# Four layer normalisations of a graph network, handled in seven column pieces, with the centring as one matrix product

**Trace summary.** One profiled execution on the slowest core, in us unless ns is written; L12 is line 12 of the kernel. 1 busy time (PEld: TensorE's weight loads), 2 busy tenths in 40 slices (PEclk: granted clock), 3 DMA queues, 4 the chain that ended last, 5 costly groups with the idle time before them and its releaser, 6 DMA issues. The chain is left out here.

```text
span 4628.7 us, 86087 instructions
## 1 busy us (share of the span) xinstructions
PE 3516.9 (76%) x20357; PEld 1697.5 (37%) x20358; DVE 2857.5 (62%) x3797; ACT 1414.9 (31%) x1952; POOL 1073.9 (23%) x1131
## 2 busy tenths in 40 slices
PE   3566666635589978888797887499989969979984
PEld 2222222212244446666644444333322223332222
DVE  6577876727444445554202112399989969989993
ACT  1012333410022222222101111022168842218880
POOL 3666764567644402211000000100000000000000
PEclk8778987866799999999798999699989989989996
DMA  2234554544699976665482665321124341113431
GB/s 62 92 129 151 175 189 174 190 151 147 239 351 359 357 236 200 189 174 169 143 276 86 229 230 173 93 78 57 35 90 134 118 112 57 57 41 108 130 101 25
DMA packets 370114, 706.52 MB, mean 153 GB/s; under 512 B 134041, under 2 KB 221208, under 8 KB 369780
## 3 DMA queue, kind: packets, MB, share of 16 engines
q1 hardware_dynamic: 226138, 366.26, 24.6%
q10 hardware_dynamic: 118818, 287.94, 17.8%
q0 software_dynamic: 25088, 51.43, 4.3%
HBM read 459.94 MB, written 220.82 MB: 147 GB/s over the span
## 5 line engine op out<-in xcount | busy, mean ns | idle before, releaser
L672 POOL DMA_INDIRECT gat<-a_table,gidx x784 | 864.8, 1103 | 438.1 <-issue 205.3
L1430 DVE CUSTOM_DVE_ANT_0 masked<-psum,mask 128x1784 bf16<-128x1784 f32 (+1 forms) x400 | 689.5, 1784 | 96.3 <-ACT mask L988 74.5
L1519 PE MATMUL psum<-one_src,one_dst 128*128 x1968 | 475.6, 378 | 356.2 <-issue 201.5
L1466 DVE SCALAR_TENSOR_TENSOR pw<-ex,c_full 128x1564 f32<-128x1564 f32 x400 | 680.8, 1780 | 49.4 <-ACT ex L1015 30.6
L1015 ACT ACTIVATE ex<-psum 128x782 f32<-128x782 f32 x800 | 610.0, 826 | 77.6 <-PE psum L1800 58.4
L1176 DVE TENSOR_SCALAR one_src<-iota_sub,src_low 128x800 f16 x984 | 381.7, 428 | 279.5 <-issue 136.9
L1775 PE MATMUL psum<-qp,kp 96*128 96x446 bf16 (+1 forms) x1400 | 345.7, 364 | 130.6 <-DVE mx L1430 62.3
L1519 PEld LDWEIGHTS psum<-one_src,one_dst 128*128 x1968 | 198.4, 105 | 616.5 <-issue 545.0
L1571 PE MATMUL psum<-c_ring,hp 128*128 128x512 bf16 (+1 forms) x2100 | 410.0, 358 | 18.7 <-ACT y L964 12.0
L1780 PE MATMUL psum<-qp,kp 96*128 96x448 bf16 x1600 | 381.4, 362 | 0.0
L1809 PE MATMUL psum<-pw,vaug 128*32 128x391 f32 x3200 | 348.8, 508 | 30.1 <-DVE pw L1466 9.8
(11 more groups left out here) (336 smaller groups left out, 3619.4 us busy)
## 6 DMA issues: line engine op xcount, KB each, us to landing
c_ring<-ct_parts SPq DMA_DIRECT2D x125, 800.0 KB
c_full<-c_whole SPq DMA_DIRECT2D x80, 977.5 KB, 5.1
a_edges<-gat SPq DMA_DIRECT2D x196, 256.0 KB
a_in<-a_edges ACTq DMA_DIRECT2D x98, 512.0 KB
r_edges<-r ACTq DMA_DIRECT2D x98, 512.0 KB
r_in<-r_edges ACTq DMA_DIRECT2D x98, 512.0 KB, 3.7
c_whole<-c_sum ACTq DMA_DIRECT2D x100, 400.0 KB
mask<-ct_parts SPq DMA_DIRECT2D x50, 800.0 KB, 4.4
```

Source lines behind the costliest of these rows:

```text
L672: g.indirect_dma_start(gat[:, s, 2 * k * P:2 * (k + 1) * P], None, a_table, bass.IndirectOffsetOnAxis(ap=gidx[:, s, k:k + 1], axis=0)).the ...
L1430: v.tensor_tensor_reduce(out=masked[:, n % 2, 0:count * width].rearrange("p (c t) -> p c t", c=count), in0=psum[:, first * BANK:(first + c ...
L1466: v.scalar_tensor_tensor(pw[:, step_slot(k), :].rearrange("p (h t) -> p h t", h=HQ), ex[:, step_slot(k), :].rearrange("p (h t) -> p h t", ...
L1519: last = t.matmul(bank(2 * k + half, n), one_dst[:, ds(slot, 1), s, :].rearrange("p o n -> p (o n)"), one_src[:, ds(slot, 1), s, half * HA ...
```

**Old kernel.**

| what | value |
|---|---|
| time, median of 3 (lowest, highest) | 4495.02 us (4483.24, 4495.08) |
| span of the profiled execution | 4628.7 us |
| busy in it: TensorE products / VectorE / ScalarE / GpSimd | 76% / 62% / 31% / 23% |
| first normalisation, product ahead of it done to x done | 2230.0 to 2271.2 us |
| second, start of the scaling (line 1372) to x done | 2445.7 to 2496.7 us |
| third, start of the residual sum (line 1395) to x done | 2892.5 to 2933.5 us |
| fourth, product ahead of it done to x done | 4572.3 to 4613.0 us |
| residual sum over 3200 columns (lines 1361, 1377, 1395, 1484) | 3.49 to 3.55 us each |
| second layer ahead of its sum: scale 1372 / add 1374 / ReLU 954 | 3.55 / 3.49 / 2.96 us |
| VectorE copy of 128 columns out of PSUM (line 1489) | 0.23 us |

**Reference program.**

```python
def _layernorm(x, axis=-1, eps=1e-05):
    m = jnp.mean(x, axis=axis, keepdims=True)
    v = jnp.var(x, axis=axis, keepdims=True)
    return (x - m) / jnp.sqrt(v + eps)

x = _layernorm(x + _L0_gnn_ref(x, ...), axis=-1)   # edge MLP, two batch norms, sum by target
x = _layernorm(x + _L1_gnn_ref(x, ...), axis=-1)   # relu(graph conv forward + backward)
x = _layernorm(x + _L2_gnn_ref(x, ..., 4), axis=-1)  # four rounds of h + relu(tanh(delta))
x = _layernorm(x + _L3_gnn_ref(x, ...), axis=-1)   # attention over edges, 8 heads
```

**Patch.** The subtraction of the mean becomes part of the product: `centref` is the identity minus `meanf`, so the product gives y minus its mean, and VectorE copies it from PSUM into y. Centring, copy, square, variance, spreading and multiplication go by the seven chunks, each handed over with its own semaphore count; TensorE issues the variance products of chunk c-2 behind the centring product of chunk c. `norm_dve` gets a function (`give`) that makes one piece of the residual sum. The products ahead of the first and fourth normalisation signal per chunk, and the second layer's scale, add and ReLU go by chunks too. One instruction that makes `centref` is added to the preparation.

```diff
+NCH = len(CHUNKS)
+        centref = sb("centref", [P, P], f32)
+        def blocks_of(c):
+            return range(CHUNKS[c][0] // P, (CHUNKS[c][0] + CHUNKS[c][1]) // P)
 
         def norm_pe(pe):
             n = norms["pe"] = norms["pe"] + 1
-            pe.wait_ge(S["ln_dve"], 3 * n - 2)
-            for c, w in CHUNKS:
-                last = nc.tensor.matmul(psum[:, c:c + w], meanf[:, :], y[:, c:c + w], start=True, stop=True)
-            last.then_inc(S["ln_psum"], 1)
-            pe.wait_ge(S["ln_sq"], n)
-            for b in range(NB):
-                last = nc.tensor.matmul(bank(7)[:, b:b + 1], z[:, b * P:(b + 1) * P], meanf[:, 0:1],
-                                        start=True, stop=True)
-            last.then_inc(S["ln_psum"], 1)
-            pe.wait_ge(S["ln_dve"], 3 * n)
-            for b in range(NB):
-                last = nc.tensor.matmul(psum[:, b * P:(b + 1) * P], rstd[:, b:b + 1].broadcast_to([P, P]), identf[:, :],
-                                        start=True, stop=True)
-            last.then_inc(S["ln_psum"], 1)
+            given, psums, squared = (n - 1) * (2 * NCH + 1), (n - 1) * (2 * NCH + 1), (n - 1) * NCH
+            def variances(c):
+                pe.wait_ge(S["ln_sq"], squared + c + 1)
+                for b in blocks_of(c):
+                    last = nc.tensor.matmul(bank(7)[:, b:b + 1], z[:, b * P:(b + 1) * P], meanf[:, 0:1],
+                                            start=True, stop=True)
+                return last
+            for c, (at, w) in enumerate(CHUNKS):
+                pe.wait_ge(S["ln_dve"], given + c + 1)
+                nc.tensor.matmul(psum[:, at:at + w], centref[:, :], y[:, at:at + w], start=True, stop=True
+                                 ).then_inc(S["ln_psum"], 1)
+                if c >= 2:
+                    variances(c - 2)
+            variances(NCH - 2)
+            variances(NCH - 1).then_inc(S["ln_psum"], 1)
+            pe.wait_ge(S["ln_dve"], given + 2 * NCH + 1)
+            for c in range(NCH):
+                for b in blocks_of(c):
+                    last = nc.tensor.matmul(psum[:, b * P:(b + 1) * P], rstd[:, b:b + 1].broadcast_to([P, P]),
+                                            identf[:, :], start=True, stop=True)
+                last.then_inc(S["ln_psum"], 1)
 
         def norm_act(act):
-            act.wait_ge(S["ln_dve"], 3 * n - 1)
-            nc.scalar.activation(z[:, :], y[:, :], ACT.Square).then_inc(S["ln_sq"], 1)
-            act.wait_ge(S["ln_psum"], 3 * n - 1)
+            for c, (at, w) in enumerate(CHUNKS):
+                act.wait_ge(S["ln_dve"], given + NCH + c + 1)
+                nc.scalar.activation(z[:, at:at + w], y[:, at:at + w], ACT.Square).then_inc(S["ln_sq"], 1)
+            act.wait_ge(S["ln_psum"], psums + NCH + 1)
             root_act(act, rstd[:, :], bank(7, NB), eps1[:, 0:1])
 
-        def norm_dve(dve):
-            dve.sem_inc(S["ln_dve"], 1)
-            dve.wait_ge(S["ln_psum"], 3 * n - 2)
-            nc.vector.tensor_tensor(y[:, :], y[:, :], psum[:, 0:NP], ALU.subtract).then_inc(S["ln_dve"], 1)
+        def norm_dve(dve, give):
+            for c, (at, w) in enumerate(CHUNKS):
+                give(c, slice(at, at + w)).then_inc(S["ln_dve"], 1)
+            for c, (at, w) in enumerate(CHUNKS):
+                dve.wait_ge(S["ln_psum"], psums + c + 1)
+                nc.vector.tensor_copy(y[:, at:at + w], psum[:, at:at + w]).then_inc(S["ln_dve"], 1)
             root_dve(dve, rstd[:, :])
             dve.sem_inc(S["ln_dve"], 1)
-            dve.wait_ge(S["ln_psum"], 3 * n)
-            nc.vector.tensor_tensor(x[:, :], y[:, :], psum[:, 0:NP], ALU.mult).then_inc(done["dve"], 1)
+            for c, (at, w) in enumerate(CHUNKS):
+                dve.wait_ge(S["ln_psum"], psums + NCH + 2 + c)
+                last = nc.vector.tensor_tensor(x[:, at:at + w], y[:, at:at + w], psum[:, at:at + w], ALU.mult)
+            last.then_inc(done["dve"], 1)
...
# ScalarE, second layer
-            act.wait_ge(S["scales_ready"], 2)
-            a.activation(y[:, :], y[:, :], ACT.Relu, bias=vec[:, 8:9]).then_inc(S["gcn_relu"], 1)
+            for c, (at, w) in enumerate(CHUNKS):
+                act.wait_ge(S["gcn_summed"], c + 1)
+                a.activation(y[:, at:at + w], y[:, at:at + w], ACT.Relu, bias=vec[:, 8:9]).then_inc(S["gcn_relu"], 1)
...
# VectorE, end of the first layer
-            dve.wait_ge(S["sums_turned"], 1)
-            do(v.scalar_tensor_tensor(y[:, :], psum[:, 0:NP], scale_down[:, 2:3].bitcast(f32), x[:, :],
-                                      ALU.mult, ALU.add))
-            norm_dve(dve)
+            def edge_sums(c, at):
+                dve.wait_ge(S["sums_turned"], c + 1)
+                return v.scalar_tensor_tensor(y[:, at], psum[:, at], scale_down[:, 2:3].bitcast(f32), x[:, at],
+                                              ALU.mult, ALU.add)
+            norm_dve(dve, edge_sums)
# second layer
-            do(v.scalar_tensor_tensor(z[:, :], psum[:, 0:NP], scale_down[:, 0:1].bitcast(f32), dsr[:, :],
-                                      ALU.mult, ALU.mult))
-            do(v.tensor_tensor(y[:, :], y[:, :], z[:, :], ALU.add))
-            dve.sem_inc(S["scales_ready"], 1)
-            dve.wait_ge(S["gcn_relu"], 1)
-            do(v.tensor_tensor(y[:, :], y[:, :], x[:, :], ALU.add))
-            norm_dve(dve)
+            for at, w in CHUNKS:
+                do(v.scalar_tensor_tensor(z[:, at:at + w], psum[:, at:at + w], scale_down[:, 0:1].bitcast(f32),
+                                          dsr[:, at:at + w], ALU.mult, ALU.mult))
+                v.tensor_tensor(y[:, at:at + w], y[:, at:at + w], z[:, at:at + w], ALU.add
+                                ).then_inc(S["gcn_summed"], 1)
+            def gcn_and_input(c, at):
+                dve.wait_ge(S["gcn_relu"], c + 1)
+                return v.tensor_tensor(y[:, at], y[:, at], x[:, at], ALU.add)
+            norm_dve(dve, gcn_and_input)
# third and fourth layer
-            do(v.tensor_tensor(y[:, :], hT[:, :], x[:, :], ALU.add))
+                return v.tensor_tensor(y[:, at], hT[:, at], x[:, at], ALU.add)
...
-            do(v.scalar_tensor_tensor(y[:, :], psum[:, 0:NP], V["v_bo"][:, 0:1], x[:, :], ALU.add, ALU.add))
+                dve.wait_ge(S["attn_psum"], c + 2)
+                return v.scalar_tensor_tensor(y[:, at], psum[:, at], V["v_bo"][:, 0:1], x[:, at], ALU.add, ALU.add)
...
# TensorE, ahead of the first and of the fourth normalisation
-            for b in range(NB):
-                last = t.matmul(psum[:, b * P:(b + 1) * P], y[:, b * P:(b + 1) * P], identf[:, :], start=True, stop=True)
-            last.then_inc(S["sums_turned"], 1)
+            for c in range(NCH):
+                for b in blocks_of(c):
+                    last = t.matmul(psum[:, b * P:(b + 1) * P], y[:, b * P:(b + 1) * P], identf[:, :],
+                                    start=True, stop=True)
+                last.then_inc(S["sums_turned"], 1)
...
-            feature_rows(W["WoT"], y, S["attn_psum"])
+            for c, w in CHUNKS:
+                t.matmul(psum[:, c:c + w], W["WoT"][:, :], y[:, c:c + w], start=True, stop=True
+                         ).then_inc(S["attn_psum"], 1)
```

More of the change, by code:

```diff
@@ L298, in gnn @@
                  "pw_ready ab_ready slot_free evicted lo_made deg_used degs_taken  over_ready halves_psum halves_taken "
-                 "scales_ready agg_done agg_psum node_psum node_taken nd_sb gcn_relu "
+                 "scales_ready agg_done agg_psum node_psum node_taken nd_sb gcn_relu gcn_summed "
                  "weff_abs squares_ready squares_psum norms_ready map_psum map_taken delta_ready tanh_ready qk_psum "
@@ L440, in norm_act @@
         def norm_act(act):
             n = norms["act"] = norms["act"] + 1
-            act.wait_ge(S["ln_dve"], 3 * n - 1)
-            nc.scalar.activation(z[:, :], y[:, :], ACT.Square).then_inc(S["ln_sq"], 1)
-            act.wait_ge(S["ln_psum"], 3 * n - 1)
+            given, psums = (n - 1) * (2 * NCH + 1), (n - 1) * (2 * NCH + 1)
+            for c, (at, w) in enumerate(CHUNKS):
+                act.wait_ge(S["ln_dve"], given + NCH + c + 1)
+                nc.scalar.activation(z[:, at:at + w], y[:, at:at + w], ACT.Square).then_inc(S["ln_sq"], 1)
@@ L445, in norm_act @@
+            act.wait_ge(S["ln_psum"], psums + NCH + 1)
             root_act(act, rstd[:, :], bank(7, NB), eps1[:, 0:1])
-        def norm_dve(dve):
+        def norm_dve(dve, give):
             n = norms["dve"] = norms["dve"] + 1
-            dve.sem_inc(S["ln_dve"], 1)
-            dve.wait_ge(S["ln_psum"], 3 * n - 2)
-            nc.vector.tensor_tensor(y[:, :], y[:, :], psum[:, 0:NP], ALU.subtract).then_inc(S["ln_dve"], 1)
+            psums = (n - 1) * (2 * NCH + 1)
+            for c, (at, w) in enumerate(CHUNKS):
[3 more added lines that the diff above has]
+                nc.vector.tensor_copy(y[:, at:at + w], psum[:, at:at + w]).then_inc(S["ln_dve"], 1)
@@ L971, in _ @@
```

(14 more changed lines are left out.)

**Predicted.** The prediction took four normalisations between barriers, which every engine waits through, as serial time. Overlap of 53 us plus 1 us of clock in each made 57 us less: 4438 us, range 4422 to 4456.

**Outcome.** Faster: a run takes 1.8% less time than it did.

The changed kernel takes 4408.25 us (median of 4, 4404.61 to 4411.26) against 4495.05 us (4483.24 to 4499.35) beside it: a ratio of 0.9819, 95% interval 0.9803 to 0.9835, so 74 to 89 us less. The forecast was 4438 us, 4422 to 4456: the direction was right, and the gain was half as large again as the 57 us that I had counted.

A forecast was written before the change was run, and what follows sets the result against it.

The forecast's parts named there:

- 53 us of overlap: Four normalisations, steps hidden by working in pieces: 13.4 + 14.7 + 11.2 + 13.4 = 53 us saved.
- A normalisation is a serial stretch between barriers, so what it saves comes off the end: Four normalisations: every engine waits through them, so each microsecond saved there shortens the kernel; the last takes 40.8 us.
- Copies and squares hide behind TensorE: Each normalisation: centring and variance products run back to back in 18.0 us, hiding DVE copies and ACT squares, 6.5 us less.
- The multiplication overlaps the broadcasts: End of each normalisation: the final multiply overlaps the broadcasts, all but the last 128 columns, 3.2 us less.
- Residual sums and the second layer's add and ReLU: Ahead of centring: sums save 3.7 us (first, fourth), 1.5 net (second, third); second's ReLU and most of add, 3.5.
- The clock adds 1 us per normalisation: Variance products: without the gap some run at 2.4 GHz; half price would give 5.4 us, but 1 us each counted.
- Two causes were named: Variance products at 0.50: the idle 6.6 us ahead of them, or the products themselves keeping the clock at 1.2 GHz.
- The case for no change: Each normalisation: handovers of seven pieces and a clock held at 1.2 GHz eat 12 us, about 4493 us; same 0.03.

**Why the prediction missed: the overlap was sized well, the clock was not.**

The main cause of the 87 us is in two parts. The larger is overlap: while VectorE and ScalarE go through their pieces TensorE is no longer idle, which is 14.4 us on the residual sums, 26.0 us on subtraction and squares and 11.3 us on the multiplication, 52 us by the two traces. The rest is TensorE's clock: products that ran at a granted 0.50 now run at 1.00 for most of their time, 22.9 us on centring and variances, 2.9 us on the broadcasts, and 5.2 us in the products that open the three stages behind, 31 us together. The sum, 83 us, lies in the timed interval of 74 to 89 us. The forecast was 57 us less, 4438 us (4422 to 4456): 53 us of overlap and 4 us of clock.

- **A normalisation is a serial stretch between barriers, so what it saves comes off the end.** Right. The four stretches became 77.6 us shorter and the timed runs 87 us.
- **Copies and squares hide behind TensorE, 6.5 us each, 26 us.** Right: the gap was 6.5 us and is gone. With the squares in one instruction again, and the variance products behind them, the kernel took 4438.15 us, 30 us more than with pieces; 15 us of that is idle time of TensorE.
- **The multiplication overlaps the broadcasts, 3.2 us each, 12.8 us.** Nearly: 2.8 us each, 11.3 us. The last piece has 128 columns, but the 512-column piece before it is still on VectorE when the last broadcast ends, so 0.7 us stay behind. With the multiplication whole again the traced tail was 3.5 us, and the kernel took 4418.91 us (4409.93 to 4426.83).
- **Residual sums and the second layer's add and ReLU, 14 us after 1.3 us of waiting in two of the normalisations.** The total was right, 14.4 us by the traces (no run tested it alone), but partly by luck: the second normalisation gained 4.1 us where 5.0 had been counted, since its scale and add take 1.8 us longer in pieces, and the third 2.9 us where 1.5 had been counted. The waiting did not show as waiting: in both, the first centring products ran at half clock, 4.87 us and 4.34 us for three pieces instead of 2.74 us, so that the squares were there in time. It was paid as clock.
- **The clock adds 1 us per normalisation, 4 us.** This is the step that failed: inside the normalisations the clock brought 25.8 us, 6.4 us each. The variance products had run at 0.50 for all their 10.8 us behind a gap of 6.5 us. Two causes were named, the gap and the narrow products themselves, and for fear of the second nearly all the gain was left out. Narrow products do lower the clock, but only some time after they start, and the gap was the larger cause of the two.
- **The next stage.** Not in the sum, and it should have been: 5.2 us. The wait of TensorE ahead of it fell from 3.8 to 1.0 us, and the 14 products that open the third stage took 5.61 us instead of 7.29 us.
- **The case for no change** was put at 4493 us, with 12 us lost in each normalisation. Taken off the 53 us of overlap, 48 us leave 5 us, so that sum gives 4490 us. Nothing of that size was lost.

What each cause of the clock gain is worth can be read from four traces. Centring and variance products together, the gap between them not counted, took in the four normalisations

| kernel | us |
|---|---|
| before: gap of 6.5 us, variance products behind it | 72.5 |
| pieces, but squares whole: gap of 3.7 us, variance products in one block behind it | 67.1 |
| pieces, variance products in one block, no gap | 55.1 |
| kernel after: variance products among the centring products, no gap | 49.6 |

So 12.0 us come with the end of the gap and 5.5 us with the mixing, which also brings 1.9 us on the broadcasts. The first 5.4 us come with the shorter gap and with a centring that begins at 1.00 in the first and fourth normalisation: 5.54 us unmixed, against 7.2 to 7.3 us before. The timed runs agree on the gap: 4438.15 us with it and 4411.06 us without, 27 us, of which 15 us are idle time. They don't resolve the mixing, 4411.06 us against 4408.25 us, and that share rests on the traces.

That narrow products lower the clock is shown, not argued. With the variance products in one block behind the centring products, nothing idle, the clock fell to 0.50 after 2.1 us in the fourth normalisation, and 30 instructions took 6.3 us where the 20 before them took 2.1. In the old order with the gap filled by dummy products, whose results nothing reads, the variance stretch took 7.7 to 8.0 us, fast at first and slow behind, and the kernel 4472.96 us against 4487.42 us. With a bfloat16 dummy of 448 columns behind every fourth instruction the clock fell all the same. With a float32 one of 448 columns behind every eighth it did not: granted 1.00 to the end of the stretch, and broadcasts in 5.85 us instead of 8.3 us. From that run an upper estimate follows for the old order: about 5.1 us on the variances and 2.5 us on the broadcasts of one normalisation, 30 us for four, if the wide products cost nothing.

The Trainium skill, "TensorE: Matmul & The Clock Gate", Part 1, says that the engine's clock is 1.2 GHz or 2.4 GHz by how busy it has been of late, and its section "Why this matters for your kernels" asks to avoid idle gaps between bursts. The first agrees with the rows here, whose steady stretches show 0.50 or 1.00. The second agrees too: behind idle gaps of 6.5 us the variance products ran at 0.50 throughout, and taking the gap away was the larger part. But in the block without a gap the clock fell all the same, and there the measurement decides.

Open is what in the wide product counts. The bfloat16 dummy and the float32 one differ in type, in length (about 0.19 us and 0.83 us) and in data (the one multiplied zeros), and no run told these apart. Type and zeros alone don't rule a product out: behind 33 such bfloat16 products back to back, 6.4 us in the old gap, the variance products started at 1.00, where behind the idle gap they started at 0.50.

**What to carry to other kernels.**

When a TensorE phase of products with one or a few columns runs at a granted 0.50, look first for idle time ahead of it: removing that was worth 12 us of clock here, beside the idle time itself. Then see if the narrow products can be mixed with wide ones that are needed anyway: here that kept 1.00 and brought another 7.4 us by the traces, too little for the timed runs to show. Price such a phase at the fast row and the slow row, and let the range of the forecast hold both. And see what the engine waits for at the end of a stage: a shorter wait is also a faster start for the next.

**What the runs showed of the hardware that was not expected.**

- A TensorE that was busy all the time was given half its clock while its products were narrow: one-column float32 products, in one block with no idle time, went from 1.00 to 0.50 after 2.1 us in the fourth normalisation. When the fall comes varies: in the first normalisation of the same run nearly the whole block of 5.6 us ran at 1.00. The three-column products that open the second stage fall likewise in the kernel after (granted clock is the third number from the end):

```profile
2110.80:2113.00 2.20, 2.20 (x20) 2.20 (x20) 0.11 (x1) 0.00 (x0) 0.00 (x0) 0.97 0.29 44
2113.00:2119.50 6.50, 6.50 (x33) 6.50 (x32) 0.00 (x0) 0.00 (x0) 0.00 (x0) 0.50 0.96 387
```

- The 50 broadcast instructions of 128 float32 columns keep a clock of 1.00 if they start at it (5.85 us) and win it back late if they don't (7.2 to 8.7 us). In the kernel after they still begin at 0.50 or fall to it early (0.64 on average in the first 1.6 us of the second normalisation), since 18 narrow instructions end the phase ahead of them. The 0.8 us of idle time between is not the reason: with wide products among the narrow ones, and only two narrow instructions at the end, the broadcasts began at 1.00 behind the same 0.8 us.
- The level lags behind what the engine does: with the squares whole, the 3.7 us in which TensorE did nothing show 1.00, and the variance products behind them 0.57 on average.
